# Second pass of a two-layer graph kernel: adjacency blocks fetched four column blocks at a time

## Chip, cores and metric

The kernel runs on one core of a Trainium2 chip. The metric is the time of the whole program on the device, in microseconds. Before the change it is 1797.8 us, the median of three runs (1795.47 to 1798.19).

## What is computed

`x` is 8192 x 128, `adj` is 8192 x 8192, both float32. Two graph layers, each with a residual and a layer norm:

```
agg = relu((adj @ x) @ W_agg);  s = sigmoid(w)[:, None]
x   = layernorm(x + s * agg + (1 - s) * x)
out = relu((adj / rowsum(adj)) @ (x @ weight)) + 1e-4
x   = layernorm(x + out)
```

## The kernel before

The 8192 rows and the 8192 columns are each cut into 16 blocks, numbered 0 to 15 (`NB`). A block (row block r, column block c) is 512 x 512 numbers, 1.05 MB, and is the unit of traffic from HBM. Row block r of the first layer needs all 16 column blocks of the adjacency against `x`. The second layer needs the same adjacency against the first layer's result z.

**First pass.** `plan` makes 16 jobs, r = 0 to 15. While job r is done, the z of the row blocks below r is already known. So for c < r a block does both layers' work at once (`unit.both`): it is split into a rounded part `a_hi` (ScalarE) and a rest `a_lo` (VectorE), and six matmuls with `x_hi`, `x_lo`, `z_hi`, `z_lo` add to `acc` and `acc_z`. Those half-done sums of the second layer are stored in HBM (`partial`). For c >= r the block is only multiplied with `x_full`.

**Second pass.** It reads the blocks with c >= r again, and multiplies them with the whole z, which GpSimd has written over `x_full` (`whole_z`, semaphore `z_ready`). The jobs alternate from both ends: r = 0, 15, 1, 14, 2, 13, ... 7, 8. There are 136 blocks, 544 units of work on TensorE: a **unit** is one quarter (t = 0 to 3) of a block, two matmul instructions of 128 x 512 in float32. After job j comes its dense layer, 4 products (8 instructions) into `fin`, placed six units after the job's last unit (`DENSE_AT`).

**Groups and buffers.** Blocks are fetched in groups of column blocks: pairs, and single blocks where r is odd. Runs of consecutive bytes in HBM are 512 B times the number of blocks in the group, so 1 KB for a pair. A group goes to one of three buffers `a_full` (`NBUF`) and comes in 16 DMAs: four chunks t, four quarters of the partitions each. SyncE issues the quarters 0 and 1 (`load_half(sp, g, 0)`), in group order; ScalarE issues 2 and 3 (`load_half(act, g, 1)`), at the place in its program that `loads_at` gives. Both wait until TensorE has finished the group that used the buffer before (`mul_done`).

**Turning.** VectorE transposes each chunk in place (`turn`) once its DMAs have landed, at the places of `chunk_at`: the four chunks of a group start 12 units ahead of the group's first unit (`TURN_AHEAD`). TensorE begins a group only when all four of its chunks are turned. VectorE also makes the sum `agg` of a job of the second pass (`aggregate`, three units after the job's last, `SUM_AT`); the dense layer waits for `agg`, and the first unit of job j waits for the `agg` of job j - 2, which used the same half of `acc`. ScalarE's `relu`, nine units after the job, waits for the dense layer and for VectorE's `inv_sum`.

Each engine runs its own program strictly in order.

Of the kernel before, what the change touches and what calls it, by code (L numbers as in the profile page):

```python
# [6 lines left out]
F32R = mybir.dt.float32r  # L7
# [4 lines left out]
P = 128  # L12
N = 8192
D = 128
# [3 lines left out]
UT = B // P  # L18
PAIR = 2
NBUF = 3  # L20
STRIPS = B // Q
NHI = 3
TURN_AHEAD = 12
HI_AHEAD = 5
LO_AHEAD = 4
SUM_AT = 3
# [9 lines left out]

class Group:
    def __init__(self, n, job, second, r, cols, first):  # L40
        self.n, self.job, self.second, self.r, self.cols, self.first = n, job, second, r, cols, first
        self.units = UT * len(cols)


class Unit:
# [21 lines left out]
def plan():  # L67

    jobs = [(False, r) for r in range(NB)]
    for r in range(NB // 2):  # L70
        jobs += [(True, r), (True, NB - 1 - r)]
    groups, units = [], []
    for j, (second, r) in enumerate(jobs):
        if second:
            order = [(r,)] * (r % 2) + [(c, c + 1) for c in range(r + r % 2, NB, 2)]
        else:
            pairs = [(c, c + 1) for c in range(0, NB, 2)]
            last = [p for p in pairs if r - 1 in p]
            order = spread([p for p in pairs if p[0] >= r and p not in last],
                           [p for p in pairs if p[0] < r and p not in last]) + last  # L80
        for cols in order:
            g = Group(len(groups), j, second, r, cols, len(units))
            groups.append(g)
            for c in cols:
                for t in range(UT):
                    units.append(Unit(len(units), g, c, t, len(units) - g.first))
    return jobs, groups, units


def build(nc, x, adj, w, w_agg, weight, out):  # L90
# [17 lines left out]
    last_use = {unit.c: unit.u for unit in units if unit.group.job == NB - 1}  # L108
    z_order = sorted(range(NB - 1), key=lambda c: last_use[c])

    landed = [64 * (n // NBUF + 1) for n in range(len(groups))]

    loads_at = {g.first + g.units: groups[g.n + NBUF] for g in groups[:-NBUF]}
    chunk_at = {}
    for g in groups:
        for t in range(UT):
            chunk_at.setdefault(g.first - TURN_AHEAD + t * len(g.cols), []).append((g, t))

    a_chunks = adj.rearrange("(S w b t i) (C q k) -> S b t C q i w k",
                             w=4, b=4, t=UT, i=Q, q=4, k=B)  # L120
# [4 lines left out]
    with ExitStack() as ctx:  # L125
        def sb(name, shape, dt=F32):
            return ctx.enter_context(nc.sbuf_tensor(name, shape, dt))
# [10 lines left out]
        def sem(name):  # L138
            return ctx.enter_context(nc.semaphore(name))
# [2 lines left out]
        x_full, x_lo = two("x_full", "x_lo", [P, NB, UT, D])  # L142

        a_full, a_lo = two("a_full", "a_lo", [P, NBUF, STRIPS * PAIR * P])
        x_hi = sb("x_hi", [P, NB, UT, D], F32R)
        z_hi = sb("z_hi", [P, NB, UT, D], F32R)
        z_lo = sb("z_lo", [P, NB, UT, D], F32R)
        a_hi = sb("a_hi", [P, NHI, STRIPS, 2 * Q], F32R)
        x1_last = sb("x1_last", [P, NB, UT])
        part = sb("part", [P, 2, B])  # L150
# [22 lines left out]
        fin = ps("fin", [P, 2, 2, B])  # L173

        chunk_loaded = [[sem(f"chunk_loaded{k}_{t}") for t in range(UT)] for k in range(NBUF)]
        turned = sem("turned")
        hi_done = sem("hi_done")
        lo_done = sem("lo_done")
# [28 lines left out]
        def wide(ap):  # L207
            return ap.unsqueeze(2).to_broadcast([P, UT, D])

        def unit_of(a, unit):  # L210

            g = unit.group
            size = STRIPS * g.units * Q
            rows = a[:, g.n % NBUF, 0:size].rearrange("p (s k) -> p s k", s=STRIPS)
            return rows[:, :, unit.at * Q:(unit.at + 1) * Q]

        def pair_of(a, unit):
# [38 lines left out]

        def load_half(queue, g, half):

            k = g.n % NBUF
            if g.n >= NBUF:  # L260

                past = groups[g.n - NBUF]
                queue.wait_ge(mul_done, past.first + past.units)
            wide_k = len(g.cols) * P
            at = (g.cols[0] % 4) * P
            for t in range(UT):
                for q in (2 * half, 2 * half + 1):
                    dst = a_full[q * Q:(q + 1) * Q, k, t * 4 * wide_k:(t + 1) * 4 * wide_k]
                    src = a_chunks[g.r // 4, g.r % 4, t, g.cols[0] // 4, q]
                    queue.dma_start(dst.rearrange("p (w k) -> p w k", w=4),  # L270
                                    src[:, :, at:at + wide_k]).then_inc(chunk_loaded[k][t], 16)

        block = ctx.enter_context(nc.Block())

# [19 lines left out]
        def _(pe):  # L294
            def product(dst, left, right, start=False):
                return nc.tensor.matmul(dst, left, right, start=start, stop=False,  # L296
                                        skip_group_check=True)

            def multiply(unit):
                u, g, c, t = unit.u, unit.group, unit.c, unit.t  # L300
                j = g.job
                dst, start = acc[:, j % 2, :], u == first_unit[j]
                if start and j >= 2:
                    pe.wait_ge(agg_ready, j - 1)
                if not unit.both:
# [6 lines left out]
                    product(dst, x_full[:, c, t, :], unit_of(a_full, unit), start=start  # L312
                            ).then_inc(mul_done, 1)
# [3 lines left out]
                lo = unit_of(a_lo, unit)  # L317
# [35 lines left out]
        def _(act):  # L353
# [45 lines left out]
                    act.dma_start(w_in[q * Q:(q + 1) * Q, 4 * S:4 * S + 4], w_rows[S, q],  # L399
                                  allow_slow_non_contiguous=True).then_inc(w_loaded, 16)  # L400
            for u in range(NU + TAIL):
                if u in loads_at:
                    load_half(act, loads_at[u], 1)
# [11 lines left out]
        @block.vector  # L415
        def _(dve):
            def turn(g, t):
                k, size = g.n % NBUF, Q * g.units * 4
                dve.wait_ge(chunk_loaded[k][t], landed[g.n])
                place = a_full[:, k, t * size:(t + 1) * size]  # L420
                nc.vector.transpose(place, place).then_inc(turned, 1)  # L421

            def low(unit):
# [184 lines left out]
```

## Time and profile before

| | |
|---|---|
| Median of three runs | 1797.8 us |
| The profiled execution | 1793.28 us, of which the span from first to last instruction is 1791.2 us |
| TensorE busy in the span | 1677.7 us (94%), granted clock 0.98 in the mean |
| VectorE, ScalarE, GpSimd busy | 1262.9, 301.5, 575.2 us |
| Read from HBM | 419.40 MB |
| Adjacency DMAs of the hardware queues | 1536 of 128 KB and 64 of 64 KB on each of SyncE and ScalarE |

Times in the trace count from the span's start. The second pass begins at about 1231 us. Busy time of TensorE is modelled at the ends of matmuls (an instruction shows 592 ns, yet they start 429 ns apart), so the distance between starts is read, and not the busy share.

### The profile page before, as it was taken

The page shows a single profiled execution, that of the slowest core. Times are in us where ns is not written, and L with a number is a line of the kernel's source. Part 1 is how long each engine was busy: PE and PEld are TensorE (multiplying, and loading weights), DVE is VectorE, ACT ScalarE, POOL GpSimd, SP SyncE. Part 2 cuts the span into 40 slices and gives each one's busy share as a digit, 9 for nine tenths or more (in the row PEclk, how much of TensorE's full clock was granted, in tenths as well). Part 3 has the DMA queues.
Part 4 walks back from the last instruction along what each step waited for, and adds up shares of the span by engine and source line. Part 5 has one row for each costly group of instructions (what it writes and reads, how often), then busy time and mean ns, then how long its engine had stood idle before and what let it go on. Part 6 is the DMA issues. An engine that isn't in the chain of part 4 may idle for free.

```text
span 1791.2 us, 17027 instructions
## 1 busy us (share of the span) xinstructions
PE 1677.7 (94%) x5312; PEld 988.4 (55%) x5312; DVE 1262.9 (71%) x1085; ACT 301.5 (17%) x401; POOL 575.2 (32%) x906
## 2 busy tenths in 40 slices
PE   5589999999999999999999999999899989999985
PEld 2234455555666677677777777775344444344442
DVE  3466767767877778788787878786667656666664
ACT  0000001111221223223233333331000000000000
POOL 0021331240340422404041423183154364444433
PEclk9799999999999999999999999999999999999998
DMA  9999999989988978978787677778999999999993
GB/s 225 207 271 282 302 266 253 262 236 256 244 238 229 241 216 220 241 190 236 203 214 209 184 201 186 194 188 230 265 262 296 285 278 290 255 291 289 263 292 85
DMA packets 483882, 428.82 MB, mean 239 GB/s; under 512 B 62224, under 2 KB 480912, under 8 KB 483792
## 3 DMA queue, kind: packets, MB, share of 16 engines
q1 hardware_dynamic: 240192, 210.08, 45.2%
q10 hardware_dynamic: 239280, 205.85, 42.9%
q0 software_dynamic: 4320, 11.80, 2.0%
q8 instruction: 42, 0.69, 0.2%
q14 instruction: 48, 0.39, 0.1%
HBM read 419.40 MB, written 8.13 MB: 239 GB/s over the span
## 4 chain that ended last, share of the span: by engine, by line
PE 76%; DMA 11%; ACTq 6%; DVE 2%; issue 2%; SPq 1%; POOL 1%; ACT 0%; POOLq 0%
PE acc L296 56%; PE acc_z L296 19%; DMA a_full<-adj 11%; ACTq L270 4%; PE fin L342 2%; ACTq L399 2%; DVE a_full L421 1%; SPq L270 1%; DVE a_lo L426 1%; DMA x_full<-x 1%; DVE agg L451 0%; SPq L279 0%; POOL sq L235 0%; DMA y_out<-y 0%; ACT act_out L387 0%
## 5 line engine op out<-in xcount | busy, mean ns | idle before, releaser
L421 DVE STREAM_TRANSPOSE a_full<-a_full 128x1024 f32<-128x1024 f32 (+1 forms) x800 | 969.2, 1217 | 456.9 <-DMA a_full<-adj 454.7
L296 PE MATMUL acc<-a_full,x_full 128*128 128x512 f32 x2176 | 963.5, 601 | 68.2 <-DVE a_full L421 32.5
L296 PEld LDWEIGHTS acc<-a_full,x_full 128*128 128x128 f32 x2176 | 415.5, 193 | 579.5 <-issue 510.5
L359 ACT ACTIVATE a_hi<-a_full 128x1024 fp32r<-128x1024 f32 x240 | 248.6, 1058 | 578.9 <-PE acc L296 274.7
L426 DVE TENSOR_TENSOR a_lo<-a_full,a_hi 128x1024 fp32r<-128x1024 f32 x240 | 307.7, 1282 | 50.7 <-ACT a_hi L359 49.2
L524 POOL DMA_DIRECT2D partial<-part x15 | 10.0, 666 | 633.7 <-ACT part L373 633.7
L296 PE MATMUL acc<-a_hi,x_lo 128*128 128x512 f32 x480 | 201.6, 420 | 2.3 <-ACT a_hi L359 2.3
L296 PE MATMUL acc_z<-a_lo,z_hi 128*128 128x512 f32 x480 | 193.7, 404 | 3.4 <-DVE a_lo L426 3.3
L296 PE MATMUL acc<-a_lo,x_hi 128*128 128x512 f32 x480 | 192.4, 401 | 0.0
L296 PE MATMUL acc_z<-a_hi,z_lo 128*128 128x512 f32 x480 | 192.3, 401 | 0.0
L296 PE MATMUL acc_z<-a_hi,z_hi 128*128 128x512 f32 x480 | 192.0, 400 | 0.0
L296 PE MATMUL acc<-a_hi,x_hi 128*128 128x512 f32 x480 | 191.1, 398 | 0.0
L235 POOL TENSOR_TENSOR sq<-sq 128x128 f32<-128x128 f32 x310 | 106.4, 343 | 24.3
L296 PEld LDWEIGHTS acc<-a_hi,x_lo 128*128 128x128 f32 x480 | 90.3, 188 | 33.6 <-issue 10.9
L296 PEld LDWEIGHTS acc_z<-a_lo,z_hi 128*128 128x128 f32 x480 | 90.3, 188 | 32.0 <-DVE a_lo L426 8.5
L296 PEld LDWEIGHTS acc<-a_hi,x_hi 128*128 128x128 f32 x480 | 90.4, 188 | 27.7 <-issue 5.0
L387 ACT ACTIVATE act_out<-fin,inv_sum 128x128 f32<-128x128 f32 x64 | 18.3, 368 | 513.9 <-PE acc L296 298.3
L296 PEld LDWEIGHTS acc_z<-a_hi,z_lo 128*128 128x128 f32 x480 | 90.3, 188 | 24.2
L296 PEld LDWEIGHTS acc<-a_lo,x_hi 128*128 128x128 f32 x480 | 90.3, 188 | 23.0
L296 PEld LDWEIGHTS acc_z<-a_hi,z_hi 128*128 128x128 f32 x480 | 90.2, 188 | 23.0
L342 PE MATMUL fin<-w,agg 128*128 128x128 f32 (+1 forms) x256 | 38.0, 295 | 24.3 <-DVE agg L451 24.2
L528 POOL TENSOR_TENSOR v<-v,act_out 128x512 f32<-128x512 f32 x16 | 20.5, 1282 | 122.4 <-ACT act_out L387 122.4
(59 smaller groups left out, 531.2 us busy)
## 6 DMA issues: line engine op xcount, KB each, us to landing
a_full<-adj SPq DMA_DIRECT2D x1536, 128.0 KB, 5.2
a_full<-adj ACTq DMA_DIRECT2D x1536, 128.0 KB, 6.0
x_full<-x SPq DMA_DIRECT2D x64, 64.0 KB, 7.6
a_full<-adj SPq DMA_DIRECT2D x64, 64.0 KB, 3.9
a_full<-adj ACTq DMA_DIRECT2D x64, 64.0 KB, 4.3
partial<-part POOLq DMA_DIRECT2D x15, 256.0 KB, 5.8
part<-partial POOLq DMA_DIRECT2D x15, 256.0 KB, 6.3
y_out<-y POOLq DMA_DIRECT2D x60, 64.0 KB, 4.9
```

The lines of the kernel that those rows point to most:

```text
L235: step(g.tensor_tensor(sq[:, :, 0:half], sq[:, :, 0:half], sq[:, :, half:2 * half], ALU.add))
L270: queue.dma_start(dst.rearrange("p (w k) -> p w k", w=4), src[:, :, at:at + wide_k]).then_inc(chunk_loaded[k][t], 16)
L296: return nc.tensor.matmul(dst, left, right, start=start, stop=False, skip_group_check=True)
L342: last = nc.tensor.matmul(out_dense(j, t), agg[:, j % 2, t * P:(t + 1) * P], w1[:, :] if second else w0[:, :], start=True, stop=True)
L359: nc.scalar.activation(a_hi[:, pair % NHI], pair_of(a_full, unit), ACT.Copy).then_inc(hi_done, 1)
L387: last = nc.scalar.activation(act_out[:, t, :], out_dense(j, t)[:, 0:D], ACT.Relu, scale=scale)
L399: act.dma_start(w_in[q * Q:(q + 1) * Q, 4 * S:4 * S + 4], w_rows[S, q], allow_slow_non_contiguous=True).then_inc(w_loaded, 16)
L421: nc.vector.transpose(place, place).then_inc(turned, 1)
L426: nc.vector.tensor_tensor(pair_of(a_lo, unit), pair_of(a_full, unit), a_hi[:, pair % NHI].bitcast(F32), ALU.subtract).then_inc(lo_done, 1)
L524: pool.dma_start(partial[r], part[:, r % 2, :]).then_inc(part_stored[r % 2], 16)
L528: step(g.tensor_tensor(v[:, :, :], v[:, :, :], act_out[:, :, :], ALU.add))
```

## The change

From the third row block of the second pass on (r = 1, 14, 2, 13, ... 7, 8) groups hold up to four column blocks, aligned to multiples of four, so the first group of a job holds 4 - r % 4 blocks and the others four. Their runs in HBM are 2 KB (512 B, 1 KB or 1.5 KB in a first group of one, two or three). Row block 0 keeps its pairs, and row block 15 its single block. These larger groups (`big`, counted from 0) have three buffers `large` of their own, each of 64 KB per partition, in the places of `x_hi`, `z_hi` and `z_lo`. The first three of them may therefore be fetched only when the first pass is over and z is whole (`z_ready` at 15): ScalarE issues its half of them at unit `ends[NB - 1] + 4`, right at the start of the second pass, and SyncE in group order as before. The matmuls, their order and the bytes fetched are the same. The place where a chunk is turned becomes the group's own number of units plus four ahead of its first unit (20 for a group of four), never earlier than the chunk before it.

```
 FOUR = 4
-TURN_AHEAD = 12
+TURN_AHEAD = 20
...
-            order = [(r,)] * (r % 2) + [(c, c + 1) for c in range(r + r % 2, NB, 2)]
+            order = [tuple(range(max(c, r), c + FOUR)) for c in range(r - r % FOUR, NB, FOUR)]
+            if r == 0:
+                order = [(c, c + 1) for c in range(0, NB, 2)]
...
+            if second and 0 < r < NB - 1:
+                g.big = sum(h.big is not None for h in groups)
...
-    landed = [64 * (n // NBUF + 1) for n in range(len(groups))]
-    loads_at = {g.first + g.units: groups[g.n + NBUF] for g in groups[:-NBUF]}
+    landed = [64 * ((g.n if g.big is None else g.big) // NBUF + 1) for g in groups]
+    bigs = [g for g in groups if g.big is not None]
+    past = [groups[g.n - NBUF] if g.big is None and g.n >= NBUF else
+            bigs[g.big - NBUF] if g.big is not None and g.big >= NBUF else None for g in groups]
+    loads_at = {}
+    for g in groups[NBUF:]:
+        before = past[g.n]
+        at = before.first + before.units if before else ends[NB - 1] + 4
+        loads_at.setdefault(at, []).append(g)
     chunk_at = {}
+    at = -TURN_AHEAD
     for g in groups:
         for t in range(UT):
-            chunk_at.setdefault(g.first - TURN_AHEAD + t * len(g.cols), []).append((g, t))
+            at = max(at, g.first - g.units - 4 + t * len(g.cols))
+            chunk_at.setdefault(at, []).append((g, t))
...
-        x_hi = sb("x_hi", [P, NB, UT, D], F32R)
-        z_hi = sb("z_hi", [P, NB, UT, D], F32R)
-        z_lo = sb("z_lo", [P, NB, UT, D], F32R)
+        large = [None] * NBUF
+        large[0], x_hi = two("large0", "x_hi", [P, NB, UT, D])
+        large[1], z_hi = two("large1", "z_hi", [P, NB, UT, D])
+        large[2], z_lo = two("large2", "z_lo", [P, NB, UT, D])
...
-            if g.n >= NBUF:
-                past = groups[g.n - NBUF]
-                queue.wait_ge(mul_done, past.first + past.units)
+            before = past[g.n]
+            if before:
+                queue.wait_ge(mul_done, before.first + before.units)
+            elif g.big is not None:
+                queue.wait_ge(mul_done, ends[NB - 1] + 1)
+                queue.wait_ge(z_ready, NB - 1)
+            buffer, loaded = room(g)
```

What this moves is seen in the order of two engines. **ScalarE at the start of the second pass**, from the last sums of the first pass on; `32x4x256` is a DMA of a pair (256 numbers are 1 KB), `act_out<-fin,gate` is the last relu of the first layer. Before:

```order
L369 ACTIVATE agg<-acc 128x512 [waits dense_done,mul_done]
L373 ACTIVATE part<-acc_z 128x512 [waits part_stored1]
L270 DMA a_full<-adj 32x4x256 [waits mul_done]
L270 DMA a_full<-adj 32x4x256 x7
L387 ACTIVATE act_out<-fin,gate 128x128 [waits act_read,dense_done]
```

And of the change:

```order
L399 ACTIVATE agg<-acc 128x512 [waits dense_done,mul_done]
L403 ACTIVATE part<-acc_z 128x512 [waits part_stored1]
L300 DMA large<-adj 32x4x384 [waits z_ready,mul_done]
L300 DMA large<-adj 32x4x384 x7
L300 DMA large<-adj 32x4x512 [waits z_ready,mul_done]
L300 DMA large<-adj 32x4x512 x7
L300 DMA large<-adj 32x4x512 [waits z_ready,mul_done]
L300 DMA large<-adj 32x4x512 x7
L300 DMA a_full<-adj 32x4x256 [waits mul_done]
L300 DMA a_full<-adj 32x4x256 x7
L417 ACTIVATE act_out<-fin,gate 128x128 [waits act_read,dense_done]
```

Three groups of 8 DMAs, for row block 1, now stand ahead of the pair that row block 0 needs fourth.

**VectorE at the end of row block 1**; the `agg<-acc,part` is that job's sum (the first shown) and that of row block 14 (the second). Before, with what stands ahead of them:

```order
L421 STREAM_TRANSPOSE a_full<-a_full 128x1024 [waits chunk_loaded2_2]
L421 STREAM_TRANSPOSE a_full<-a_full 128x1024 [waits chunk_loaded2_3]
L451 TENSOR_TENSOR agg<-acc,part 128x512 [waits part_loaded1,dense_done,mul_done]
L421 STREAM_TRANSPOSE a_full<-a_full 128x1024 [waits chunk_loaded0_0]
L421 STREAM_TRANSPOSE a_full<-a_full 128x1024 [waits chunk_loaded0_1]
L421 STREAM_TRANSPOSE a_full<-a_full 128x1024 [waits chunk_loaded0_2]
L459 RECIPROCAL inv_sum<-fin 128x4 [waits act_done,dense_done]
L421 STREAM_TRANSPOSE a_full<-a_full 128x1024 [waits chunk_loaded0_3]
L451 TENSOR_TENSOR agg<-acc,part 128x512 [waits part_loaded0,dense_done,mul_done]
```

And of the change, from the last chunk of row block 2's first group (two blocks) on:

```order
L451 STREAM_TRANSPOSE large<-large 128x1024 [waits large_loaded2_3]
L451 STREAM_TRANSPOSE large<-large 128x2048 [waits large_loaded0_0]
L451 STREAM_TRANSPOSE large<-large 128x2048 [waits large_loaded0_1]
L481 TENSOR_TENSOR agg<-acc,part 128x512 [waits part_loaded1,dense_done,mul_done]
L451 STREAM_TRANSPOSE large<-large 128x2048 [waits large_loaded0_2]
L451 STREAM_TRANSPOSE large<-large 128x2048 [waits large_loaded0_3]
L489 RECIPROCAL inv_sum<-fin 128x4 [waits act_done,dense_done]
L481 TENSOR_TENSOR agg<-acc,part 128x512 [waits part_loaded0,dense_done,mul_done]
```

Two chunks of row block 2's second group, the first of four blocks, now stand ahead of row block 1's sum. That group's buffer is the one which row block 1's own last group uses.

**VectorE at the end of row block 13**, of the change; the sum is that of row block 13, the chunk ahead of it belongs to row block 3's third group:

```order
L451 STREAM_TRANSPOSE large<-large 128x2048 [waits large_loaded2_2]
L451 STREAM_TRANSPOSE large<-large 128x2048 [waits large_loaded2_3]
L489 RECIPROCAL inv_sum<-fin 128x4 [waits act_done,dense_done]
L451 STREAM_TRANSPOSE large<-large 128x2048 [waits large_loaded0_0]
L481 TENSOR_TENSOR agg<-acc,part 128x512 [waits part_loaded0,dense_done,mul_done]
```

That chunk's buffer is the one which row block 13's only group uses.

## Rows read from the trace of the kernel before

**Rows 1.** The page, part 1: span and TensorE's busy time.

```profile
span 1791.2 us, 17027 instructions
PE 1677.7 (94%) x5312; PEld 988.4 (55%) x5312; DVE 1262.9 (71%) x1085; ACT 301.5 (17%) x401; POOL 575.2 (32%) x906
```

**Rows 2.** Waits of TensorE from 1301 to 1777 us: total, times, longest.

```profile
PE fin L342 <- DVE agg L451: 24.2, 12, 4.6
...
PE acc L296 <- DVE a_full L421: 7.8, 7, 1.9
PE acc L296 <- issue: 1.6, 2, 1.3
```

**Rows 3.** Timeline of TensorE, same stretch: start, us, what, [idle before].

```profile
1301.78 3.71 PE L296 MATMUL acc<-a_full,x_full 128*128 128x512 f32 x4 [9.94 <-DVE agg L447]
1305.33 1.06 PE L342 MATMUL fin<-w,agg 128*128 128x129 f32 x8
1306.22 3.60 PE L296 MATMUL acc<-a_full,x_full 128*128 128x512 f32 x8
...
1310.55 46.52 PE L296 MATMUL acc<-a_full,x_full 128*128 128x512 f32 x108
...
1364.29 1.16 PE L342 MATMUL fin<-w,agg 128*128 128x129 f32 x8 [1.52 <-DVE agg L451]
...
1439.85 2.09 PE L342 MATMUL fin<-w,agg 128*128 128x129 f32 x8 [4.57 <-DVE agg L451]
1441.73 27.66 PE L296 MATMUL acc<-a_full,x_full 128*128 128x512 f32 x60
...
1774.71 1.16 PE L342 MATMUL fin<-w,agg 128*128 128x129 f32 x8 [0.79 <-DVE agg L451]
```

**Rows 4.** Windows: busy per engine, then PEclk, DMA share, GB/s.

```profile
1330.00:1360.00 30.00, 29.68 (x70) 12.84 (x69) 20.86 (x18) 0.00 (x0) 14.28 (x28) 1.00 1.11 327
...
1310.00:1750.00 440.00, 407.06 (x997) 183.25 (x996) 284.32 (x259) 16.00 (x56) 205.59 (x391) 0.98 1.03 283
...
1440.00:1450.00 10.00, 10.00 (x24) 5.31 (x25) 7.12 (x7) 1.14 (x4) 8.89 (x17) 0.74 0.80 218
```

**Rows 5.** DMA queues of the whole span (q1 SyncE or ScalarE, q0 GpSimd).

```profile
DMA packets 483882, 428.82 MB, mean 239 GB/s; under 512 B 62224, under 2 KB 480912, under 8 KB 483792
...
q1 hardware_dynamic: 240192, 210.08, 45.2%
...
q0 software_dynamic: 4320, 11.80, 2.0%
```

**Rows 6.** Timeline of ScalarE where the second pass begins.

```profile
1222.13 12.89 ACTq L270 DMA_DIRECT2D a_full<-adj  x16
1235.12 0.60 ACT L369 ACTIVATE agg<-acc 128x512 f32<-128x512 f32 x1 [14.72 <-PE acc L296]
1235.61 0.59 ACT L373 ACTIVATE part<-acc_z 128x512 f32<-128x512 f32 x1
1239.03 4.86 ACTq L270 DMA_DIRECT2D a_full<-adj  x8
```

**Rows 7.** Timelines there: GpSimd's last z, VectorE's last chunk of the fourth pair.

```profile
1227.88 1.26 POOL L548 TENSOR_TENSOR x_full<-z_hi,z_lo 128x512 f32<-128x512 f32 x1 [4.42 <-PE acc L296]
```

```profile
1250.74 1.25 DVE L421 STREAM_TRANSPOSE a_full<-a_full 128x1024 f32<-128x1024 f32 x1 [0.57 <-DMA a_full<-adj]
```

**Rows 8.** VectorE's groups by form, 1301 to 1777 us: busy, mean ns.

```profile
L421 DVE STREAM_TRANSPOSE a_full<-a_full 128x1024 f32<-128x1024 f32 x221 | 274.7, 1244 | 160.8 <-DMA a_full<-adj 160.3
L421 DVE STREAM_TRANSPOSE a_full<-a_full 128x512 f32<-128x512 f32 x24 | 16.8, 703 | 4.2 <-DMA a_full<-adj 3.8
L451 DVE TENSOR_TENSOR agg<-acc,part 128x512 f32<-128x512 f32 x15 | 9.8, 655 | 9.1 <-PE acc L296 9.1
```

**Rows 9.** ScalarE's adjacency DMAs, 1231 to 1775 us: issue ns min/median/max, landing.

```profile
L270 ACTq DMA_DIRECT2D a_full<-adj x560: 317/453/1550, 1231.3 to 1756.7; - x187
...
DMA to landing us min/median/max: 2.2/6.2/10.2
```

More of the change, by code:

```diff
@@ L20 @@
 NBUF = 3
+FOUR = 4
 STRIPS = B // Q
 NHI = 3
-TURN_AHEAD = 12
+TURN_AHEAD = 20
 HI_AHEAD = 5
@@ L42, in __init__ @@
         self.units = UT * len(cols)
+        self.big = None
 class Unit:
@@ L175, in build @@
         chunk_loaded = [[sem(f"chunk_loaded{k}_{t}") for t in range(UT)] for k in range(NBUF)]
+        large_loaded = [[sem(f"large_loaded{k}_{t}") for t in range(UT)] for k in range(NBUF)]
         turned = sem("turned")
@@ L208, in wide, with room @@
             return ap.unsqueeze(2).to_broadcast([P, UT, D])
+        def room(g):
+            if g.big is None:
+                return a_full[:, g.n % NBUF, :], chunk_loaded[g.n % NBUF]
+            return (large[g.big % NBUF][:, :, :, :].rearrange("p c t d -> p (c t d)"),
+                    large_loaded[g.big % NBUF])
         def unit_of(a, unit):
             g = unit.group
-            size = STRIPS * g.units * Q
-            rows = a[:, g.n % NBUF, 0:size].rearrange("p (s k) -> p s k", s=STRIPS)
+            rows = a[:, 0:STRIPS * g.units * Q].rearrange("p (s k) -> p s k", s=STRIPS)
             return rows[:, :, unit.at * Q:(unit.at + 1) * Q]
@@ L257, in load_half @@
         def load_half(queue, g, half):
-            k = g.n % NBUF
-            if g.n >= NBUF:
-                past = groups[g.n - NBUF]
-                queue.wait_ge(mul_done, past.first + past.units)
+            before = past[g.n]
[5 more added lines that the diff above has]
+            buffer, loaded = room(g)
             wide_k = len(g.cols) * P
@@ L267, in load_half @@
                 for q in (2 * half, 2 * half + 1):
-                    dst = a_full[q * Q:(q + 1) * Q, k, t * 4 * wide_k:(t + 1) * 4 * wide_k]
+                    dst = buffer[q * Q:(q + 1) * Q, t * 4 * wide_k:(t + 1) * 4 * wide_k]
                     src = a_chunks[g.r // 4, g.r % 4, t, g.cols[0] // 4, q]
                     queue.dma_start(dst.rearrange("p (w k) -> p w k", w=4),
-                                    src[:, :, at:at + wide_k]).then_inc(chunk_loaded[k][t], 16)
+                                    src[:, :, at:at + wide_k]).then_inc(loaded[t], 16)
         block = ctx.enter_context(nc.Block())
@@ L311, in multiply @@
                         pe.wait_ge(z_ready, z_order.index(c) + 1 if c < NB - 1 else NB)
-                    product(dst, x_full[:, c, t, :], unit_of(a_full, unit), start=start
+                    product(dst, x_full[:, c, t, :], unit_of(room(g)[0], unit), start=start
                             ).then_inc(mul_done, 1)
@@ L316, in multiply @@
                 hi = a_hi[:, pair % NHI, :, (t % 2) * Q:(t % 2 + 1) * Q]
-                lo = unit_of(a_lo, unit)
+                lo = unit_of(a_lo[:, g.n % NBUF, :], unit)
                 dst_z, start_z = acc_z[:, j % 2, :], u == first_z[j]
@@ L401, in _ @@
             for u in range(NU + TAIL):
-                if u in loads_at:
-                    load_half(act, loads_at[u], 1)
+                for g in loads_at.get(u, []):
+                    load_half(act, g, 1)
                 if u == 40:
@@ L417, in turn @@
             def turn(g, t):
-                k, size = g.n % NBUF, Q * g.units * 4
-                dve.wait_ge(chunk_loaded[k][t], landed[g.n])
-                place = a_full[:, k, t * size:(t + 1) * size]
+                size, (buffer, loaded) = Q * g.units * 4, room(g)
+                dve.wait_ge(loaded[t], landed[g.n])
+                place = buffer[:, t * size:(t + 1) * size]
                 nc.vector.transpose(place, place).then_inc(turned, 1)
```

## The prediction

> **What bounds the kernel now.** I read the page first. TensorE is busy 94% of the span [rows 1], so it sets the pace almost everywhere. The change touches only the second pass, so the waits of TensorE there come next, from 1301.8 us, where its first unit of row block 1 starts, to the last dense layer. They are small and all at the ends of jobs: 24.2 us for VectorE's sums ahead of dense layers in 12 places, 7.8 us for turned chunks, 1.6 us besides, 33.6 us together [rows 2]. The timeline gives the pace between them: 108 instructions in 46.52 us, the last of which counts 0.59, so 45.93 / 107 = 0.429 us each, 0.858 us a unit, 3.43 us a block, 13.7 us for four; a dense layer takes 1306.22 - 1305.33 = 0.89 us [rows 3]. From 1301.8 on there are 476 units and 16 dense layers: 408.6 + 14.2 = 422.8 us. The trace takes 1774.71 + 1.16 - 1301.78 = 474.1 us. So 51.3 us are lost, 33.6 us as waits and some 18 us as slower matmuls after them. The reader sees how: after a wait of 4.57 us the dense layer takes 1.88 us to the next matmul instead of 0.89, and 60 instructions take 27.66 us instead of 25.9 [rows 3], while the granted clock of 1440 to 1450 us is 0.74 of full speed (between the levels of 1.2 and 2.4 GHz) [rows 4]: 2.75 us for such a wait. After a wait of 1.52 us nothing is seen [rows 3].
>
> Why do they wait? TensorE uses 1.049 MB per 3.43 us, 306 GB/s. The DMA engines deliver 283 GB/s in the mean of 1310 to 1750 us and 327 in a good stretch [rows 4]. VectorE, in order, waits for chunks with its transposes (160.3 us in this stretch, [rows 8]), and the sum of a job stands behind them. Where row blocks end, pairs and singles leave only 10 to 14 us between a buffer's release and its need.
>
> **Part 1: longer runs.** No hardware DMA of 2 KB runs is in this trace, so I bound it. Per queue, q1 needs 45.2% of 16 x 1791.2 us = 12,954 us for 240,192 packets and 210.08 MB (mostly 1 KB), q0 2.0% = 573 us for 4320 packets and 11.80 MB (mostly 4 KB) [rows 5]. Two unknowns, a time per packet and one per MB, give 17 ns and 42.4 us. A DMA of adjacency has 128 data packets and 16 closing ones. Per MB that is 1099 packets or 60.9 us with 1 KB, 549 packets or 51.7 us with 2 KB: 1.18 times as fast. The 2.0% is a rounded number, so this is the upper bound; the lower one is no gain. The mean of 283 times 1.18 is 334 GB/s, less some 18 GB/s for outputs and partial sums (8 MB in 440 us). I take 312 GB/s for the adjacency: a group of four, 4.19 MB, in 13.4 us. At the lower bound it is 265 GB/s and 15.8 us.
>
> The Trainium skill, "DMA: Bandwidth & Descriptors", in its comparison of hardware descriptor generations, gives 2 KiB per partition as the least transfer that saturates the DMA engines before the newest chip. By it the upper bound would hold; no run here shows it yet.
>
> Transposes cost the same in sum: 1244 ns for 1024 numbers, 703 for 512 [rows 8], so 2.3 to 2.4 us for 2048. VectorE has room (284 of 440 us, [rows 4]). Issues halve, which costs nobody anything: 453 ns each [rows 9] beside 13.7 us of matmuls.
>
> **Part 2: the start of the second pass.** It begins at 1231.3 us, as ScalarE issues its half of the fourth pair at 1239.03 [rows 6], when the first pair (8 units and a dense layer, 7.8 us) is done. Now 24 DMAs for row block 1 stand ahead of that half. z is whole at 1227.88 + 1.26 [rows 7], so nothing holds them: they go out from 1236.2 on, 24 x 0.453 = 10.9 us of issue [rows 6, 9], and they carry half of 11 blocks, 5.77 MB. The fourth pair is due at 1231.3 + 24 x 0.858 + 0.89 = 1252.8; before, its last chunk was turned at 1252.0 [rows 7], 0.8 us early. No cover is left. Until it is whole, the engines must move 5.77 MB, the pair's 2.10 MB, and the halves of the fifth and sixth pair which SyncE issues meanwhile, 2.10 MB: 9.97 MB at 312 GB/s is 32.0 us, with 2.2 us to land [rows 9] and 1.24 to turn 1271.6. TensorE stalls 18.8 us, and by the row of 1301.78, where four instructions take 3.71 us instead of 1.88 after a wait of 9.94 [rows 3], 1.8 us more. Bounds: 7.87 MB if SyncE's halves come last, 12 us; 22 us at 283 GB/s.
>
> A rule bears on this, against the change: the same page of the Trainium skill says, under "Queues, rings and completion order", that descriptors of one ring are consumed in order and that an engine alternates between rings. By it ScalarE's half of the pair can't pass the large groups before it, and the stall comes out as above.
>
> The bytes are not lost, they are fetched early. The 9.94 us for which TensorE waited at 1291.8 with 1.8 of slow start go: they came from a single and a pair fetched too late. In their place SyncE's halves of row block 1 are late, as they are issued only when the sixth pair is done. From then 20 units (17.2 us) remain to row block 1's first; the sum of row block 0 stands behind chunks 0 and 1 of its second group: 4.7 MB at 312 GB/s, 2.2, 2.4 and 0.65 us [rows 8] are 20.2: 3 us. In all 20.6 + 3 - 11.7 = **+12 us**: row block 1 starts at 1314 instead of 1301.8.
>
> **Part 3: the rest.** There the reserve is three groups of up to 4.19 MB instead of 2.10, so between groups of four 27 us lie from release to need, and 13.4 + 2.2 + 2.4 = 18.0 are needed. The trace's waits go, but at small groups (a first group of a job takes a whole buffer) new ones come. Following the order:
> - End of row block 1: its sum stands behind two chunks of a group released at that same end. 2.10 MB in 6.7, 2.2, 2.4 and 0.65 us: 12.0; the dense layer is due after 6 units, 5.1 us. **6.8 us.**
> - Row block 13 (three), then row block 3 (one, four): 16 units and a dense layer are 14.6 us against 18.0: 3.4 us; then row block 13's sum stands behind the first chunk of the next group, 22.1 against 19.7 us: 2.4. **5.8 us.**
> - Row block 9 to row block 7 (four | one, four, four): 17.2 against 18.0, then 8.6 against 5.9. **3.5 us.**
> - The others (4 to 11, 5 to 10, 10 to 6) come out at 0 to 1 us either way.
>
> That is 16.1 us; the first two cost 2.75 each at the slower clock, the third 1: 22.6 us. 422.8 + 22.6 = 445.4 instead of 474.1: **-29 us**. The end (1791.2 - 1775.9 = 15.3 us, normalizing and storing the last block) stays.
>
> **Sum.** +12.3 - 28.7 = -16.4. Against the profiled execution 1793.3 gives 1776.9. The median of the runs lies 4.5 us above that execution, so I forecast 1797.8 - 16.4 = 1781.4, say **1782 us**. A measurement tells this kernel from no change at about 0.2%, 3.6 us.
>
> **Rivals.**
> *Long runs are no faster.* For it: the engines' share is 1.03 in the mean already [rows 4]. Against: 327 GB/s in a stretch of 1 KB runs. At 265 GB/s, 124.8 - 11.5 = 113.3 MB take 428 us, with the last turn and the last four blocks 444, with the boundaries of part 3 (16) 460 instead of 474; the start costs 22 + 1.8 + 3 - 11.7 = +15. Net +1: 1799 us, no change.
> *The waits at the ends of jobs stay* (the slower side). VectorE's sums stand behind chunks that land late, as before, only that the chunk is twice as long. If the stretch keeps its 51.3 us while the start costs 12, it is 1810 us. It decides from 42 us lost in the stretch on. For it: the order at the ends of row blocks 1 and 13. Against: in most boundaries the group ahead of the sum was released 16 units before the end.
> *The start is nearly hidden and TensorE never waits again:* start 12 + 1.8 - 11.7, no 3: +2; stretch 422.8 plus 5: -46. 1754 us. For it: 334 GB/s would leave 1 to 2 us less at each place. Against: the two places where a chunk is only released at the moment it is needed.
>
> **How the numbers follow.** Forecast 0.55, no faster runs 0.13, waits stay 0.14, all hidden 0.18. The forecast's own range, with 18.8 us moved to 12 or 22 and the stalls of part 3 to half or double, is 1766 to 1800. Over all cases 8 in 10 lie in 1760 to 1805. Faster: 0.18, the forecast but for its upper end (0.49), and the better part of the first rival (0.08): 0.75. Slower: 0.14 and 0.03. Same: 0.08.
>
> **What would show it.** A wait of TensorE of 12 to 22 us near 1253 for a chunk of `a_full`, released by a DMA of ScalarE, and the granted clock down behind it; row block 1's first unit near 1314. GB/s above 327 where the queues are full. Waits of 3 to 7 us at dense layers near the ends of row blocks 1, 13 and 9, and almost none elsewhere. No wait at 1253 would prove part 2 wrong; waits at twelve dense layers would prove part 3 wrong; a stretch that stays under 290 GB/s with a share above 1 would prove part 1 wrong.

## The result and the profile after

| | before | after |
|---|---|---|
| Median of four runs | 1796.6 us (1790.7 to 1798.2) | 1818.7 us (1815.3 to 1824.3) |
| Span of the profiled execution | 1791.2 us | 1822.5 us |

The change makes the kernel slower: ratio 1.0132, 95% interval 1.0096 to 1.0168. 1782 us were forecast, within 1760 to 1805. The profiled execution of the change is the slowest of its four, so the two profiles lie 31 us apart and the medians 22. Of `turn_late` below, one execution of six fell to a granted clock of 0.73 (2208.8 us) and is left out.

The page of the changed kernel, part 1, beside [rows 1]: TensorE's busy time is the same, its share is less.

```profile
span 1822.5 us, 16473 instructions
PE 1679.4 (92%) x5312; PEld 992.8 (54%) x5312; DVE 1242.1 (68%) x973; ACT 301.1 (17%) x401; POOL 573.2 (31%) x906
```

TensorE's waits in the changed kernel from row block 1's first unit on (1331 to 1808 us), beside [rows 2]: total, times, longest. There are fewer than before, but they are longer, and their sum is 37.3 us (without the 7.6, which ends at the start of this stretch) where it was 33.6.

```profile
PE fin L372 <- DVE agg L481: 27.8, 7, 10.4
PE acc L326 <- DVE large L451: 9.5, 3, 5.9
PE acc L326 <- DVE agg L477: 7.6, 1, 7.6
```

TensorE's timeline in the changed kernel, beside [rows 3]; in brackets the wait before the piece:

```profile
1239.92 15.62 PE L326 MATMUL acc<-a_full,x_full 128*128 128x512 f32 x36
1282.67 40.96 PE L326 MATMUL acc<-a_full,x_full 128*128 128x512 f32 x88 [27.13 <-DVE a_full L451]
1331.26 3.78 PE L326 MATMUL acc<-large,x_full 128*128 128x512 f32 x4 [7.63 <-DVE agg L477]
...
1400.82 2.09 PE L372 MATMUL fin<-w,agg 128*128 128x129 f32 x8 [8.35 <-DVE agg L481]
...
1475.03 3.78 PE L326 MATMUL acc<-large,x_full 128*128 128x512 f32 x4 [5.89 <-DVE large L451]
1489.22 2.09 PE L372 MATMUL fin<-w,agg 128*128 128x129 f32 x8 [10.41 <-DVE agg L481]
...
1741.89 1.98 PE L326 MATMUL acc<-large,x_full 128*128 128x512 f32 x4 [1.85 <-DVE large L451]
1747.21 2.09 PE L372 MATMUL fin<-w,agg 128*128 128x129 f32 x8 [3.33 <-DVE agg L481]
...
1806.00 1.16 PE L372 MATMUL fin<-w,agg 128*128 128x129 f32 x8 [0.78 <-DVE agg L481]
```

The span is cut in three for all that follows. The **start** runs from the second pass's first unit (1231.3 before; 1233.9 after, as eight matmuls of row block 15 and the pass's first units stand in one piece from 1230.45; counted that way it is 1231.1 before) to row block 1's first unit. The **stretch** runs from there to the end of the last dense layer. The end is 15.3 us in both. The first pass does the same work in every kernel below that computes and took 1228.8 to 1240.4 us in the profiled executions, so below the start and the stretch say more than the whole.

| | before | after | forecast of the difference |
|---|---|---|---|
| first pass | 1231.3 | 1233.9 | 0 |
| start | 70.5 | 97.4 | +12.3 |
| stretch | 474.1 | 475.9 | -28.7 |

In the start the kernel loses 26.9 us, more than twice the forecast, and the stretch gains nothing at all.

Windows of the changed kernel (columns as in [rows 4]): the stretch, the wait of 27.1 us with what stands ahead of it, two places in the start, and one in the stretch where the queues are full.

```profile
1330.00:1810.00 480.00, 438.59 (x1080) 201.46 (x1080) 276.89 (x169) 18.24 (x64) 219.01 (x418) 0.95 0.89 256
1238.00:1280.00 42.00, 17.54 (x47) 7.92 (x45) 7.47 (x6) 2.16 (x6) 8.93 (x16) 0.74 1.09 292
1280.00:1290.00 10.00, 7.33 (x11) 3.10 (x12) 9.19 (x8) 0.00 (x0) 5.45 (x13) 0.57 1.08 198
1320.00:1330.00 10.00, 3.63 (x9) 1.33 (x7) 8.46 (x5) 0.00 (x0) 0.00 (x0) 0.81 1.08 201
1610.00:1620.00 10.00, 7.99 (x22) 4.07 (x21) 8.72 (x5) 0.00 (x0) 6.43 (x14) 0.83 1.06 362
```

Up to 362 GB/s are seen in 10 us, where the best 10 us of the stretch of before show 337, but the mean share of the DMA engines is 0.89 where it was 1.03: they are often idle. And in two windows of the start they are fully busy (1.08) at only 198 and 201 GB/s. Those two facts are the questions for the experiments.

### The profile page after: what moved, and what is told of

The parts are those of the page before. It is cut to its first block, busy times and chain, and to the rows that moved or that the text cites. A ratio compares the mean times of both kernels' runs of the same rounds, so it can differ in the third digit from the quotient of the medians.

```text
span 1822.5 us, 16473 instructions
## 1 busy us (share of the span) xinstructions
PE 1679.4 (92%) x5312; PEld 992.8 (54%) x5312; DVE 1242.1 (68%) x973; ACT 301.1 (17%) x401; POOL 573.2 (31%) x906
## 4 chain that ended last, share of the span: by engine, by line
PE 79%; DMA 10%; ACTq 5%; issue 2%; DVE 2%; POOL 1%; SPq 0%; ACT 0%; POOLq 0%; DVEq 0%
PE acc L326 59%; PE acc_z L326 19%; DMA large<-adj 5%; DMA a_full<-adj 5%; ACTq L300 3%; PE fin L372 2%; ACTq L429 2%; DVE a_full L451 1%; SPq L300 0%; DVE a_lo L456 0%; DVE agg L481 0%; POOL sq L261 0%; DMA y_out<-y 0%; POOL y_out L597 0%; ACT act_out L417 0%
## 5 line engine op out<-in xcount | busy, mean ns | idle before, releaser
L451 DVE STREAM_TRANSPOSE a_full<-a_full 128x1024 f32<-128x1024 f32 x548 | 671.0, 1232 | 313.8 <-DMA a_full<-adj 311.8
L326 PE MATMUL acc<-a_full,x_full 128*128 128x512 f32 x1224 | 543.5, 601 | 75.8 <-DVE a_full L451 53.9
L326 PE MATMUL acc<-large,x_full 128*128 128x512 f32 x952 | 420.8, 602 | 17.1 <-DVE large L451 9.5
L326 PEld LDWEIGHTS acc<-a_full,x_full 128*128 128x128 f32 x1224 | 234.1, 193 | 359.6 <-issue 293.9
L451 DVE STREAM_TRANSPOSE large<-large 128x2048 f32<-128x2048 f32 (+3 forms) x140 | 276.2, 1984 | 167.7 <-DMA large<-adj 167.3
L326 PEld LDWEIGHTS acc<-large,x_full 128*128 128x128 f32 x952 | 182.9, 194 | 243.2 <-issue 220.2
L326 PEld LDWEIGHTS acc<-a_hi,x_lo 128*128 128x128 f32 x480 | 90.6, 189 | 34.6 <-issue 11.9
```

## The experiments

Two theories about the start: **order** (ScalarE's halves of the pairs stand behind its halves of the large groups) against **bytes** (too much is fetched for the time). Two about the stretch: **order** (sums and inverses stand behind chunks in VectorE's program, and ScalarE's loads behind a relu that waits for such an inverse) against **late data**. In the short diffs `late` is true in the second pass.

### Fetching alone: `dma_phases` and `dma_quarters`

Seven and six phases, one after the other, with no computation:

```
+PHASES = [("both_1k", 2, (0, 1), (2, 3)), ("both_2k", 4, (0, 1), (2, 3)),
+          ("sp_half_2k", 4, (0, 1), ()), ("act_half_2k", 4, (), (2, 3)),
+          ("sp_all_2k", 4, (0, 1, 2, 3), ()), ("low_half_two_queues_2k", 4, (0,), (1,)),
+          ("sp_half_1k", 2, (0, 1), ())]
```

> This kernel leaves out all computation: it only fetches blocks of the adjacency in seven phases, each waiting for the one before, so that the rate of each pattern is read alone. Per phase 16 column blocks of one row block, 16.8 MB (8.4 MB where one half of the partitions is named). Phases: (1) 1 KB runs, partitions 0-63 from SyncE and 64-127 from ScalarE; (2) the same with 2 KB runs; (3) 2 KB, SyncE's half alone; (4) 2 KB, ScalarE's half alone; (5) 2 KB, SyncE issues all four quarters; (6) 2 KB, both queues, but both into partitions 0-63; (7) 1 KB, SyncE's half alone. Theory 'one half is slow by itself': phases 3, 4 and 7 run at about 200 GB/s, phase 2 at 340 or more, 10 to 20% over phase 1. If the limit is the half of the partitions, phase 5 runs at over 300 and phase 6 at about 200. If it is the queue, phase 5 stays at about 200 and phase 6 gets over 300. Rival 'the 200 GB/s in the changed kernel came from something beside it' : phases 3 and 4 run at 300.

Windows of this kernel (PEclk, share and GB/s are the last three), one inside each phase, in their order:

```profile
10.00:50.00 40.00, 0.00 (x0) 1.00 1.11 342
60.00:100.00 40.00, 0.00 (x0) 1.00 1.06 340
120.00:130.00 10.00, 0.00 (x0) 1.00 1.07 203
160.00:190.00 30.00, 0.00 (x0) 1.00 1.07 205
200.00:270.00 70.00, 0.00 (x0) 1.00 1.07 224
280.00:310.00 30.00, 0.00 (x0) 1.00 1.07 210
320.00:350.00 30.00, 0.00 (x0) 1.00 1.14 203
```

Runs of 1 KB give 342 GB/s and runs of 2 KB 340: without computation **the longer run is worth nothing**, and the 10 to 20% expected of these phases did not come. What the whole kernels show of it is compared further down. One half alone gives 203 to 205, whichever queue it comes from and whatever the run. A queue alone over all partitions gives 224, and two queues in one half 210: neither of the two single explanations holds.

```
+PHASES = [("sp_0_2", 4, (0, 2), ()), ("sp_0_act_2", 4, (0,), (2,)),
+          ("sp_0_2_act_1_3", 4, (0, 2), (1, 3)), ("sp_0", 4, (0,), ()),
+          ("sp_0_2_1_3", 4, (0, 2, 1, 3), ()), ("both_1k_0_2_1_3", 2, (0, 2), (1, 3))]
```

> This kernel too leaves out all computation and only fetches, in six phases that wait for each other (16 column blocks of one row block each, quarters 0 to 3 are partitions 0-31, 32-63, 64-95, 96-127). Phases: (1) SyncE quarters 0 and 2, 8.4 MB; (2) quarter 0 from SyncE, 2 from ScalarE, 8.4 MB; (3) SyncE 0 and 2, ScalarE 1 and 3, 16.8 MB; (4) SyncE quarter 0 alone, 4.2 MB; (5) SyncE all four in the order 0, 2, 1, 3, 16.8 MB; (6) as 3 with 1 KB runs. Theory 'the rate hangs on how many partitions are written at one time': phase 1 and 5 run at 300 or more from one queue, phase 2 too, phase 4 at 200 or less, phase 3 and 6 at 343. Rival 'a queue alone gives about 225': phases 1 and 5 stay at 205 to 225, phase 2 at over 300.

```profile
20.00:30.00 10.00, 0.00 (x0) 1.00 1.07 237
50.00:60.00 10.00, 0.00 (x0) 1.00 1.06 353
80.00:130.00 50.00, 0.00 (x0) 1.00 1.07 247
150.00:160.00 10.00, 0.00 (x0) 1.00 1.03 194
180.00:230.00 50.00, 0.00 (x0) 1.00 1.07 232
250.00:300.00 50.00, 0.00 (x0) 1.00 1.14 251
```

The theory on partitions falls. The rival holds nearly (one queue gives 237 and 232, a little over its 205 to 225, and two give 353), and a thing that neither had foreseen comes out in phase 3: with both queues writing into both halves of the partitions the rate is 247, while each queue in its own half gives 342 and 353. So in these kernels the full rate was seen only with **both queues at work, SyncE below and ScalarE above partition 64, at the same time** (the halves exchanged were not tried). When one half runs late and is fetched alone, the engines look fully busy at 200 GB/s. The queues of the changed kernel show that this is what the windows at 1280 and 1320 us were. Packets, MB and share of SyncE's queue (q1) and ScalarE's (q10), first from 1238 to 1275 us, then from 1275 to 1282.6, then from 1320 to 1330:

```profile
q10 hardware_dynamic: 4903, 7.09, 68.2%
q1 hardware_dynamic: 4188, 3.81, 37.4%
...
q10 hardware_dynamic: 1707, 1.56, 112.8%
q1 hardware_dynamic: 21, 0.02, 1.0%
...
q1 hardware_dynamic: 1125, 2.01, 107.5%
```

First ScalarE's queue moves 192 GB/s and SyncE's 103; then ScalarE's is nearly alone at 205; at 1320 SyncE's is alone at 201. Why a half alone does not get more was not tried.

### ScalarE's first fill late: `late_fill`

```
+    single = [g for g in groups if g.second and g.r == NB - 1][0]
+    FILL = past[single.n].first + past[single.n].units
...
-        at = before.first + before.units if before else ends[NB - 1] + 4
+        at = before.first + before.units if before else FILL
```

> The changed kernel, but ScalarE issues its half of the first three large groups where SyncE does, after the sixth pair of row block 0, and no longer at the start of the second pass. Theory 'queue order': the wait of 27.1 us near 1255 goes (under 2 us), row block 1 starts 70 to 78 us after the second pass begins instead of 97, and the time falls by 20 to 27 us, to about 1793 to 1798. Rival 'too few bytes per time': the bytes fetched early are missed later, so the wait moves to the start of row block 1 and behind it, and the time falls by less than 8 us. The waits at the ends of row blocks 1 and 13 stay in both.

1796.0 us, ratio to the kernel before 1.0015 (0.9992 to 1.0039): 23 us less than the change. The 27 us wait is gone; TensorE's timeline of this kernel has only 1.3 us in its place, and then 10.8 before row block 1, which starts 71.8 us after the pass's first unit (1236.6) instead of 97.4. The stretch takes 472.3 us. "Order" holds for the start; under "bytes" less than 8 of the 23 us would have come. A little may be bytes all the same: the wait before row block 1 is 10.8 us where the change had 7.6.

```profile
1273.29 24.30 PE L328 MATMUL acc<-a_full,x_full 128*128 128x512 f32 x56 [1.34 <-DVE a_full L453]
1308.35 3.78 PE L328 MATMUL acc<-large,x_full 128*128 128x512 f32 x4 [10.76 <-DVE agg L479]
```

### Sums first, chunks later: `turn_late`

```
-            at = max(at, g.first - g.units - 4 + t * len(g.cols))
+            at = max(at, g.first - 12 + 2 * t if g.big is not None else g.first - g.units - 4 + t * len(g.cols))
...
+                late = u > ends[NB]
+                if late and u - SUM_AT in job_ending:
+                    aggregate(job_ending[u - SUM_AT])
+                if late and u - RELU_AT in job_ending:
+                    inverse(job_ending[u - RELU_AT])
                 for g, t in chunk_at.get(u, []):
                     turn(g, t)
...
-                if u - SUM_AT in job_ending:
+                if not late and u - SUM_AT in job_ending:
                     aggregate(job_ending[u - SUM_AT])
-                if u - RELU_AT in job_ending:
+                if not late and u - RELU_AT in job_ending:
                     inverse(job_ending[u - RELU_AT])
```

> The changed kernel, but in VectorE's program alone, in the second pass, the chunks of large groups are turned 12, 10, 8 and 6 units ahead of the group instead of 20, 16, 12 and 8, and at one and the same unit a job's sum and inverse stand ahead of chunks. The start is left as it is. Theory 'sums and inverses behind chunks': the wait of 8.35 us at the end of row block 1 goes to under 2 us, and the 10.4 us at the end of row block 13 to under 3, as ScalarE's relu no longer holds its own loads back; the wait of 5.9 us for row block 3's first group of four stays; the time falls by 12 to 20 us. Rival 'the data are late anyway': the waits only change their name from sums to chunks, and the time falls by less than 4 us. A second rival: chunks turned so late are not ready in time, and it is slower.

1786.2 us, 0.9946 (0.9922 to 0.9971): 32 us less than the change, more than expected. The stretch takes 442.1 us instead of 475.9 (its floor, worked out before the prediction's sum, is 422.8), and the start 90.8 instead of 97.4, as the wait of 7.6 us falls to 1.4 (the 27 us wait stays, at 27.5). Its waits in the stretch:

```profile
PE acc L326 <- DVE large L451: 8.7, 3, 5.4
PE fin L372 <- DVE agg L481: 5.3, 2, 4.6
PE acc L326 <- DVE agg L477: 1.4, 1, 1.4
```

The 8.35 and the 10.41 us are gone, the 5.4 for row block 3's first group of four is there, as expected; a wait of 4.6 us at row block 14's dense layer is new. Neither rival holds: the data were there, or came because ScalarE could ask for them. The edit puts sums and inverses first and turns the chunks later; how much each of these gives was not tried.

The place of the 10.41 us in the changed kernel shows how. Timelines of VectorE and ScalarE:

```profile
1472.66 2.31 DVE L451 STREAM_TRANSPOSE large<-large 128x2048 f32<-128x2048 f32 x1 [1.08 <-DMA large<-adj]
1474.90 0.14 DVE L489 RECIPROCAL inv_sum<-fin 128x4 f32<-128x4 f32 x1
1486.28 2.31 DVE L451 STREAM_TRANSPOSE large<-large 128x2048 f32<-128x2048 f32 x1 [11.24 <-DMA large<-adj]
1488.52 0.65 DVE L481 TENSOR_TENSOR agg<-acc,part 128x512 f32<-128x512 f32 x1
```

```profile
1475.16 0.37 ACT L417 ACTIVATE act_out<-fin,inv_sum 128x128 f32<-128x128 f32 x1 [55.50 <-DVE inv_sum L489]
...
1476.10 14.37 ACTq L300 DMA_DIRECT2D large<-adj  x14
```

Row block 2's dense layer ends at 1460.4. Its inverse stands behind four late chunks and comes at 1474.9. ScalarE's relu waits for it, and behind the relu stand ScalarE's halves of the next group. They go out at 1476, land at 1486, and VectorE waits for them ahead of row block 13's sum, on which TensorE's dense layer waits. VectorE, ScalarE and the DMAs hold one another in a ring.

### One queue for the large groups: `sp_issues_all_late`

```
             for g in groups:
                 load_half(sp, g, 0)
+                if g.big is not None:
+                    load_half(sp, g, 1)
...
-                    load_half(act, g, 1)
+                    if g.big is None:
+                        load_half(act, g, 1)
```

> As the kernel whose fill is late, and besides SyncE issues both halves of every large group, ScalarE none, so no load waits behind a relu. Theory 'ScalarE's loads stand behind its relu': compared with the late fill, the second wait at row block 13 (10.4 us) falls to under 5 us, and the time by 5 to 10 us. Rival 'one queue can't feed it': if a queue alone gives 200 GB/s, row block 1 on takes 124.8 MB / 200 = 620 us and the kernel is over 100 us slower. If the limit is the half of the partitions and not the queue, this does not happen.

1949.0 us, 1.0857 (1.0823 to 1.0892): the rival. The stretch takes 617.8 us, 620 were worked out from 200 GB/s. The window of this kernel from 1330 to 1900 us has a share of 1.03 at 211 GB/s:

```profile
1330.00:1900.00 570.00, 425.38 (x971) 192.61 (x969) 258.18 (x153) 14.86 (x52) 198.06 (x379) 0.86 1.03 211
```

It says nothing on ScalarE's loads behind relu, since the rate hides it. That chain rests on the timelines above and on `turn_late`.

### Both edits: `both_late`

The edits of `late_fill` and `turn_late` together.

> The changed kernel with both edits: ScalarE's first fill late, and sums and inverses ahead of chunks. Theory that these two orders are the whole loss: the gains add, -23 from the fill and -32 from the order on 1818.7, so 1764 us, some 30 us under the kernel before: row block 1 starts about 70 us after the second pass and takes 442 us to the last dense layer. Rival 'early bytes carried the rest': without the early halves the waits after row block 1's start grow, and it is 1775 to 1790.

1760.9 us, 0.9814 (0.9786 to 0.9842). The gains of the two edits (23 and 32) add, 1764 was expected. Start 63.6, stretch 445.7 us.

### The pairs with the same order: `pairs_sums_first`, twice

The kernel before, with VectorE's order alone changed:

```
-            chunk_at.setdefault(g.first - TURN_AHEAD + t * len(g.cols), []).append((g, t))
+            at = g.first - TURN_AHEAD + t * len(g.cols)
+            if g.second and 0 < g.r < NB - 1:
+                at = max(last_at, g.first - 9 + 2 * t)
+            last_at = at
+            chunk_at.setdefault(at, []).append((g, t))
```

and the sums and inverses ahead of the chunks, as in `turn_late`.

> The kernel before (pairs, 1 KB runs, its three buffers), but in VectorE's program alone, from row block 1 on, sums and inverses stand ahead of chunks and the chunks are turned 9, 7, 5 and 3 units ahead of their group. Theory 'order, not run length': the pairs gain most of what the fours gain by it: the stretch from row block 1 on falls from 474 to 445 to 455 us, the time by 18 to 28 us. Rival 'reserve': pairs have 10 to 14 us from release to need, which is too little with any order, and the time falls by less than 8 us.

1758.8 us, 0.9810 (0.9775 to 0.9844), 36 us less than before, by the order and the places of VectorE's program alone and with none of the change; 18 to 28 were expected. The start takes 65.8 us and the stretch 444.5, nearly the 445.7 of groups of four with both edits. "Reserve" falls.

### Small groups apart: `both_late_small_apart`

```
-            if second and 0 < r < NB - 1:
+            if second and 0 < r < NB - 1 and len(cols) > PAIR:
                 g.big = sum(h.big is not None for h in groups)
+            else:
+                g.small = sum(h.big is None for h in groups)
```

> As with both edits, and first groups of one or two blocks go to the three small buffers, so they no longer take a large one. Theory 'a small group in a large buffer leaves too little time for the next group of four': the waits of 4.6 and 5.4 us at row blocks 14 and 13 go, the time falls by 6 to 14 us against both edits. Rival 'the DMAs are the bound there': the waits stay, under 4 us of difference.

1767.1 us, 0.9843 (0.9811 to 0.9875), 6 us slower than both edits, where 6 to 14 us less were expected. In the profiled execution the stretch takes 446.2 us, as with both edits (445.7), so the new wait costs what the buffers give; most of the rest of the difference lies in the first pass. All waits at small groups went, but one of 16.7 us came:

```profile
1364.39 16.19 PE L331 MATMUL acc<-large,x_full 128*128 128x512 f32 x32 [16.74 <-DVE large L456]
```

ScalarE's timeline shows why: its place for a load is the release of the buffer, and the small buffers were free long before, so 24 DMAs of three small groups stand ahead of relus and of the large group that is needed first.

```profile
1310.10 28.38 ACTq L305 DMA_DIRECT2D a_full<-adj  x24
1338.60 1.14 ACT L422 ACTIVATE act_out<-fin,inv_sum 128x128 f32<-128x128 f32 x4 [84.45 <-PE acc L331]
...
1342.73 0.32 ACTq L305 DMA_DIRECT2D large<-adj  x1
```

It is the mistake of the start once more.

### Every load in group order: `all_in_order`

```
-    loads_at = {}
+    loads_at, last_load = {}, 0
...
+        at = last_load = max(at, last_load)
         loads_at.setdefault(at, []).append(g)
```

> As with both edits and small groups apart, and ScalarE's loads stand in the order of the groups, as SyncE's do (none earlier than the group before it). Theory 'a queue's order is the cause wherever a half comes late': the wait of 16.7 us near 1364 goes, as the loads of the small groups no longer stand ahead of the fourth large one and of relu; no wait over 3 us is left behind row block 1's start, the stretch from there on takes 425 to 432 us instead of 446, and the time is 1742 to 1752 us. Rival 'it was the bytes': the wait at the fourth large group stays at over 8 us under another name.

> The kernel with pairs and sums first once more, on the same chip as the one before. The theory that only order matters gives 1755 to 1762 us again, and leaves the groups of four, with every order mended, at most 5 to 15 us ahead through their larger reserve. Rival 'no difference': both within 4 us.

**1744.1 us**, 0.9714 (0.9686 to 0.9741), 49 us under the kernel before and 75 under the change. TensorE's waits from 1290 us on:

```profile
PE acc L332 <- DVE agg L483: 3.7, 1, 3.7
PE fin L378 <- DVE agg L487: 0.8, 1, 0.8
```

The stretch takes 425.9 us, 3 above its floor: it has its first unit at 1300.92 and its last dense layer at 1725.63.

```profile
1300.92 3.68 PE L332 MATMUL acc<-large,x_full 128*128 128x512 f32 x4 [3.72 <-DVE agg L483]
...
1725.63 1.16 PE L378 MATMUL fin<-w,agg 128*128 128x129 f32 x8 [0.79 <-DVE agg L487]
```

The pairs beside it take 1756.2 us (0.9797, 0.9767 to 0.9827). With every order mended, groups of four with six buffers are worth 12 us. A stretch of `all_in_order`, and one of the same length of `pairs_sums_first_2`, each among those with the highest rate of its kernel:

```profile
1310.00:1380.00 70.00, 70.00 (x176) 32.00 (x175) 50.59 (x31) 3.42 (x12) 36.82 (x74) 1.00 1.07 355
...
1560.00:1630.00 70.00, 70.00 (x176) 31.97 (x175) 50.10 (x45) 3.44 (x12) 32.85 (x61) 1.00 1.11 317
```

The DMA engines read as busy in both, at 355 GB/s and at 317. This does not settle the worth of a long run either way: TensorE waits in neither and uses 306 GB/s, the groups of four run ahead of it into six buffers, and the pairs' three buffers come free only as fast as it goes on. How the 12 us divide between rate, group size and number of buffers was not tried.

## Why the prediction was wrong

Between the two profiled executions lie +31.3 us, where -16.4 were forecast. Of these 47.7 us, 30.5 are in the stretch (part 3), 14.6 in the start (part 2) and 2.6 in the first pass. (The sum enters the start as +12.3 where its terms give 11.9, which decides nothing.)

**What bounds the kernel** held: TensorE's pace of 0.429 us per instruction and the floor of 422.8 us, which the last kernel comes within 3 us of. That the time lost before came from too little reserve was wrong in the main: of the 51.3 us lost in the stretch, the kernel with pairs gets 29.6 back by VectorE's program alone.

**Part 1, longer runs.** The reason given for this step failed, and with it the single rate. The gain worked out from two queues' packets, up to 1.18, is 0.99 in the phases (342 and 340 GB/s). It set GpSimd's large packets against packets of other queues in other company; that the 2.0% was rounded matters little, as it moves the result only from 1.16 to 1.20. Whether long runs gain anything beside computation stays open: `all_in_order` reached 355 GB/s over 70 us and the pairs 317, but the pairs may have been held to what TensorE uses. In the changed kernel the DMA engines stood idle too often for it to matter: 256 GB/s in the stretch at a share of 0.89. The 312 GB/s were below what both halves together can carry and far above what one half alone does. The trace showed the rate as one number, and I used it as one number everywhere. The Trainium skill ("DMA: Bandwidth & Descriptors", in its comparison of hardware descriptor generations) gives 2 KiB per partition as the least transfer that saturates the DMA engines before the newest chip. A pair's DMA already brings four runs of 1 KB to each partition, so read as bytes of a DMA and not of a run it spoke for no gain, and the phases agree with that.

**Part 2, the start.** The place, the releaser and the cause were right, and `late_fill` shows it: a wait for a pair's chunk near 1255, behind 24 DMAs of ScalarE. Its size, 27.1 us instead of 18.8, comes from a mis-sized term, the 9.97 MB at 312 GB/s: 32.0 us. From ScalarE's first large DMA at 1238 us to 1280, when the last of the pair is about to be turned, the engines moved 12.25 MB at 292 GB/s, 42.0 us. The 2.3 MB more are by this reckoning what was in flight already and what GpSimd moved, both put at nothing. Until 1275 the rate was 302 GB/s, close to the forecast; then SyncE's halves were done and ScalarE's ran nearly alone at 205. ScalarE's 24 issues took 21.9 us instead of 10.9, which cost little, as the DMA engines were fully busy all the while (1.09). At row block 1's first unit 7.6 us came instead of 3: the sum stood behind chunks as forecast (1.4 us are left in `turn_late`), and SyncE's halves ran alone at 201 GB/s. The Trainium skill ("DMA: Bandwidth & Descriptors", "Queues, rings and completion order") has the descriptors of one ring consumed in order; the 27.1 us agree with it.

**Part 3, the stretch.** This step cost the prediction its sign: 475.9 us where 445.4 were forecast, made of 37.3 us of waits for 16.1, and 15.8 us of slower matmuls for 6.5. The waits at row blocks 1 (8.35 for 6.8) and 9 (1.85 and 3.33, for 3.5 together) were found from the order, and came longer by 1.5 and 1.7 us. At row block 13, 16.3 us came for 5.8: the part missing is the chain through the inverse, relu and ScalarE's loads, which the same listing of orders would have shown; I followed sums only and let every load go out when its buffer was free. At the ends of row blocks 4, 11, 5 and 10 four waits of 1.0 to 2.0 us, 6.7 together, came where 0 to 1 each was expected. The slower clock was priced at three places only: behind the waits of 8.35, 10.41 and 3.33 us the dense layer takes 1.88 us to the next matmul instead of 0.89, but behind one of 2.01 us it takes 1.54, and the granted clock is 0.95 in the stretch's mean against 0.98. That `turn_late`, with the order mended, takes 442.1 us beside the 445.4 forecast is luck: the sums' waits that the forecast had added are gone there, and other waits, of 8.7 us for chunks and 4.6 at row block 14, stand in their place.

**The rivals.** "The waits at the ends of jobs stay" is what happened: it needed 42 us lost in the stretch, 53.1 were; it had 0.14 and 1810 us. "Long runs are no faster" is true of the phases and open for the whole kernels, and it is not what decided. Two things on record said so ahead of time: [rows 8] with VectorE waiting 160 us for chunks with all sums behind them, and the order at row block 1. I priced the one place and not the habit.

## What to carry to other kernels

Where an engine runs in order, everything that others wait for belongs ahead of everything that waits for far transfers; look at each kind of instruction behind such a wait (sums, inverses, and the loads behind those that wait for them), not only at the first. A queue's loads belong in the order in which they are needed, however early a buffer is free; prefetching more by one of two queues delays the other half of what is needed now. Before paying for larger transfers, mend the order: here it gave 36 us by itself, and only with every order mended did larger groups and more buffers give 12 more.

## What the runs showed of the hardware

For DMAs of 32 partitions, 128 or 256 KB each, with no computation beside them: 340 to 353 GB/s where SyncE's queue writes below and ScalarE's above partition 64 at the same time; 247 to 251 where both queues write both halves; 224 to 237 from one queue over both halves; 203 to 210 in one half, from one queue or two; 194 for one quarter. Runs of 1 and 2 KB do not differ there (342 and 340, 251 and 247). In all of these the engines' busy share reads 1.03 to 1.14, so the share doesn't tell a fast pattern from a slow one. Where both queues were full, ScalarE's with runs of 1.5 to 2 KB and SyncE's with runs of 1 KB (1238 to 1275 us of the changed kernel), ScalarE's moved 192 GB/s and SyncE's 103.
